# ScalarE rectifies the pair differences, GpSimd takes the rounding constant off, in the projection stage of a quantized vision block

### Which function is being tuned?

```python
xq = fake_quant(x, axis=-1)          # x: edge maps, one scale per channel
wq = fake_quant(qkv_w, axis=0)
qkv = xq @ wq.T + qkv_b              # 32 x 256 tokens, 3 x 256 outputs
q, k, v = ...                        # 16 heads of 16
attn = softmax(einsum(fake_quant(q), fake_quant(k)) * scale)
out = einsum(attn, fake_quant(v))    # per-tensor ranges: min and max of all of q, k, v
h = layernorm(x + proj(fake_quant(out)))
h = layernorm(h + moe(h))
# fake_quant: scale = (max - min)/255; q = clip(round(x/scale) + zp, 0, 255); (q - zp)*scale
```

### Which lines change?

ScalarE no longer takes MAGIC off the activations from chunk 2 on; it rectifies the pair differences, (n, 0) behind its third eviction of chunk n and (n, 1) behind the first eviction of chunk n+1. GpSimd no longer rectifies; it takes MAGIC off the activations of chunk n+2 behind the second difference of chunk n. Chunks 0 and 1 are prepared as before.

```diff
 # ScalarE
-                        def integers(n):
-                            act.wait_ge(s_xa, 2 * n + 2)
-                            if n >= 2:
-                                act.wait_ge(s_v[2 * (n % 2) + 1], n // 2)
-                            nc.scalar.activation(xr[n % 2][:, :, :], xa[:, :, :], ACT.Copy, bias=-MAGIC).then_inc(s_xr, 1)
+                        def rectified(n, q):
+                            act.wait_ge(s_dif, 2 * n + q + 1)
+                            o = over[n % 2][:, q, :, :]
+                            nc.scalar.activation(o, o, ACT.Relu).then_inc(s_over, 1)
...
-                        integers(1)
+                        act.wait_ge(s_xa, 4)
+                        nc.scalar.activation(xr[1][:, :, :], xa[:, :, :], ACT.Copy, bias=-MAGIC).then_inc(s_xr, 1)
                         for n in range(NCH):
...
                                 if m < 2 and n + 2 < NCH:
                                     rounded(n + 2, m)
-                                if m == 2 and n + 2 < NCH:
-                                    integers(n + 2)
+                                if m == 0 and n > 0:
+                                    rectified(n - 1, 1)
+                                if m == 2:
+                                    rectified(n, 0)
+                        rectified(NCH - 1, 1)
 # GpSimd
                             nc.gpsimd.tensor_tensor(o, first, second, ALU.subtract).then_inc(s_dif, 1)
-                            pool.wait_ge(s_dif, 2 * n + q + 1)
-                            nc.gpsimd.tensor_scalar(o, o, BIG, 0.0, ALU.min, ALU.max).then_inc(s_over, 1)
+
+                        def integers(n):
+                            pool.wait_ge(s_xa, 2 * n + 2)
+                            pool.wait_ge(s_v[2 * (n % 2) + 1], n // 2)
+                            nc.gpsimd.tensor_scalar(xr[n % 2][:, :, :], xa[:, :, :], 1.0, -MAGIC, ALU.mult, ALU.add).then_inc(s_xr, 1)
...
                         for n in range(NCH):
                             for q in range(2):
                                 excess(n, q)
+                            if n + 2 < NCH:
+                                integers(n + 2)
```

### Where does the old version spend its time?

How to read it: one execution, slowest core, us unless ns; L and a number is a source line. 1 busy time by engine, 2 the same in 40 slices (tenths; PEclk the granted TensorE clock), 3 DMA queues, 4 the chain that set the end, 5 groups by cost and what they waited for, 6 DMA issues and landing times. The chain is left out here.

```text
span 964.1 us, 18010 instructions; the slowest of 8 cores (959.6 to 964.1 us)
## 1 busy us (share of the span) xinstructions
PE 876.4 (91%) x6709; PEld 593.3 (62%) x6788; DVE 744.0 (77%) x1582; ACT 524.4 (54%) x671; POOL 401.5 (42%) x465
## 2 busy tenths in 40 slices
PE   4999998999908999999999999999997499999996
PEld 4989997788702444444444444444443377788775
DVE  4888887699988999999999999999994464356323
ACT  3444544788602767787778777767776122222221
POOL 3247443487743323364456443333300623223322
PEclk9999999899956999999999999999999589999999
DMA  6645551396633233323321222122100100000000
GB/s 207 214 154 174 169 166 61 132 336 249 263 134 110 73 122 123 115 80 123 126 67 54 73 78 78 47 72 76 45 6 1 45 1 1 1 1 1 22 1 23
DMA packets 35335, 92.18 MB, mean 96 GB/s; under 512 B 6576, under 2 KB 16688, under 8 KB 35120
## 3 DMA queue, kind: packets, MB, share of 16 engines
q1 hardware_dynamic: 35248, 91.03, 27.7%
HBM read 59.68 MB, written 27.26 MB: 90 GB/s over the span
## 5 line engine op out<-in xcount | busy, mean ns | idle before, releaser
L1014 DVE TENSOR_REDUCE neg_max<-pS 128x2 f32<-128x512 f32 x512 | 342.1, 685 | 25.9 <-PE pS L860 18.5
L959 ACT ACTIVATE probs<-pST,exp_scale 128x1024 f32<-128x1024 f32 x256 | 281.3, 1114 | 128.5 <-PE pST L883 124.2
L860 PE MATMUL pS<-K,Q 128*128 128x512 bf16 x435 | 171.5, 395 | 9.8 <-DVE K L1007 7.4
L897 PE MATMUL pO<-probs,V 128*32 128x256 f32 x2048 | 163.4, 391 | 3.1 <-ACT ot L966 1.5
L883 PE MATMUL pST<-qT,K 128*128 128x256 bf16 x1024 | 154.2, 274 | 8.5 <-issue 4.6
L454 PE MATMUL pc<-band_hi,gray_hi 128*128 128x260 f32 x384 | 111.3, 290 | 16.6 <-POOL gray_lo L272 13.4
L883 PEld LDWEIGHTS pST<-qT,K 128*128 128x128 bf16 x1024 | 99.8, 98 | 39.3 <-issue 3.2
L860 PEld LDWEIGHTS pS<-K,Q 128*128 128x128 bf16 x512 | 49.6, 97 | 103.7 <-DVE neg_max L1014 63.0
L454 PE MATMUL pc<-band_hi,gray_lo 128*128 128x260 f32 x384 | 110.4, 288 | 0.0
L454 PE MATMUL pc<-band_lo,gray_hi 128*128 128x260 f32 x384 | 110.4, 287 | 0.0
L1249 POOL TENSOR_TENSOR prod_lo<-raw,prod_hi 128x512 fp32r<-128x512 f32 x36 | 47.3, 1313 | 129.5 <-ACT prod_hi L1320 129.5
(11 more groups left out here) (274 smaller groups left out, 1743.2 us busy)
## 6 DMA issues: line engine op xcount, KB each, us to landing
xin<-x SPq DMA_DIRECT2D x32, 768.0 KB, 4.5
raw<-qkv_scratch SPq DMA_DIRECT2D x32, 768.0 KB, 4.4
qkv_scratch<-qk SPq DMA_DIRECT2D x16, 1024.0 KB, 5.7
qkv_scratch<-vt SPq DMA_DIRECT2D x16, 512.0 KB, 2.9
K<-k_int SPq DMA_DIRECT2D x248, 16.0 KB, 1.8
gate_raw<-gate_t SPq DMA_DIRECT2D x4, 576.0 KB, 5.4
up_raw<-up_t SPq DMA_DIRECT2D x4, 576.0 KB, 5.4
down_raw<-down_t SPq DMA_DIRECT2D x4, 576.0 KB, 5.3
```

The costliest lines, as they stand in the source:

```text
L860: nc.tensor.matmul(pS[c % 2][:, :, :], Q[r][:, g, qt * P:qt * P + P], K[r][:, g, 2 * h2:2 * h2 + 2, :], start=True, stop=True).then_inc(s_ ...
L897: last = nc.tensor.matmul(pO[32 * j:32 * j + 32, g % 2, :], V[r][:, kt, 8 * (g // 2) + 2 * j + g % 2, :], pr_[g % 2][:, j, kt, :], start=( ...
L959: nc.scalar.activation(pr_[g % 2][:, 2 * h2:2 * h2 + 2, :, :], pST[h2][:, :, :, :], ACT.Exp, scale=esc[:, 0:1]).then_inc(s_exp, 1)
L1014: nc.vector.tensor_reduce(nm[n % 2][:, qt, 4 * g + 2 * h2:4 * g + 2 * h2 + 2], pS[c % 2][:, :, :], AXX, ALU.max, negate=True).then_inc(s_r ...
```

### How long did it take before?

| | |
|---|---|
| time, median of 3 runs | 965.77 us (965.5 to 966.5) |
| profiled execution: its time / span of its slowest core | 965.85 us / 964.1 us |
| busy share of the span: PE, DVE, ACT, POOL | 91%, 77%, 54%, 42% |
| first q/k matmul of the projection stage, last one (starts) | 171.0 us, 261.9 us |
| busy in 205 to 215 us: PE, DVE, ACT, POOL | 10.00, 9.93, 8.04, 8.29 us |
| busy in 265 to 275 us: PE, DVE, ACT, POOL | 0.00, 9.93, 0.00, 4.42 us |
| TensorE's granted clock in 205 to 215, 275 to 285, 300 to 320 us | 1.00, 0.50, 0.85 |

### What was expected?

A ScalarE-GpSimd loop of 7.6 us a chunk was to replace VectorE's 6.02: first subtraction near 181 us, thirteen loops to near 280, about 10 more, stage end near 290, 12 us later; 977 us, range 970 to 984.

### Faster or slower?

The kernel now needs 2.5% more time.

| | before | after |
|---|---|---|
| time, median | 965.88 us (965.5 to 966.5) | 990.24 us (988.54 to 990.87) |
| ratio after / before | | 1.0249, interval 1.0235 to 1.0262 |
| span of the slowest core in the profiled execution | 964.1 us | 986.8 us |
| projection stage on VectorE: first `vt` reduction to the end of the last extremum | 178.41 to 277.63: 99.2 us | 177.59 to 299.98: 122.4 us |
| TensorE's first attention matmul starts | 287.14 us | 309.08 us |

The change costs 24.4 us by the medians and 22.7 us between the two profiled executions (964.1 and 986.8 us); the profiled one of the changed kernel was its fastest, so some 1.7 us stand in no trace. The stage that the change touches is 122.4 - 99.2 = 23.2 us longer. From the first attention matmul to the end of the span the two kernels take 677.0 and 677.7 us: next to nothing is lost or given back there.

A forecast was written before the change was run, and what follows sets the result against it.

The forecast's parts named there:

- the direction: Whole kernel: the change makes it slower, chance 0.90, against 0.06 for faster and 0.04 for same.
- the size: Whole kernel: 977 us predicted, range 970 to 984, with the changed stage ending 12 us later.
- VectorE sets the pace before, at 6.02 us a chunk: Stage that changes: VectorE takes 6.02 us a chunk, busy 9.93 us in 10; TensorE needs about 5.6 and waits.
- The busy sums hardly move, the order does: GpSimd loses two 0.78 us rectifications, gains about 1.25 us; ScalarE loses 1.06 us, gains two passes of about 0.6.
- A loop closes from engine to engine, slower than VectorE: Through single-buffered `xa`, rounding waits for GpSimd's last-placed subtraction, closing a ScalarE-GpSimd loop once a chunk, 7.6 us against 6.02.
- The loop takes 7.4 to 7.5 us undisturbed, 7.6 with VectorE beside it: ScalarE-GpSimd loop: eight steps plus five handovers of about 0.09 us; differences 1.3 us undisturbed, up to 1.7 beside VectorE.
- About 10 us follow the last subtraction: Stage's end: chunk 15's matmuls, its evictions and VectorE's last values and scores take about 10 us more.
- TensorE's shorter idle time may give back a microsecond: Ahead of the attention: TensorE idles less, which may give back a microsecond.
- The first subtraction on GpSimd: Start of the loop's thirteen turns on GpSimd: this subtraction should end near 181 us.

### Why the direction was right and the size was not

The main cause of the measured outcome: the change closes a loop through ScalarE and GpSimd that takes 8.3 us a chunk, where VectorE, busy without a break, had taken 6.0 us for most chunks. The activations rounded by ScalarE lie in one buffer, so the next rounding waits for the subtraction on GpSimd; that stands last in GpSimd's list, behind a difference that waits for ScalarE's fourth eviction, which stands behind a rectification that waits for the first difference. With the subtraction moved between the two differences, and nothing else, the time was 967.98 us in place of 990.24 (1.0009 of the kernel before, timed beside it); with a second buffer for the rounded activations it was 969.06 (1.0019).

Point by point:

- *VectorE sets the pace before, at 6.02 us a chunk.* VectorE is full there, so this is right in the main, but 6.02 us is not its work alone, nor every chunk's. It holds one reduction lengthened beside GpSimd, 1.79 us for 0.69. The last full chunk of the kernel before, with all four reductions at 0.68 or 0.69 us, took 4.92 us; some others took 6.4 to 7.5, and the mean from the first chunk to the last was 6.28. VectorE in the kernel before, a lengthened reduction and then that last chunk:

```profile
223.95 1.79 DVE L624 CUSTOM_DVE_ANT_1 pair_excess<-pair_excess,qk 128x512 f32<-128x512 f32 x1
...
267.71 0.68 DVE L607 CUSTOM_DVE_ANT_1 vt<-pv,v_bias 128x512 f32<-128x512 f32 x1
...
272.01 0.69 DVE L624 CUSTOM_DVE_ANT_1 pair_excess<-pair_excess,qk 128x512 f32<-128x512 f32 x1
...
272.63 0.69 DVE L607 CUSTOM_DVE_ANT_1 vt<-pv,v_bias 128x512 f32<-128x512 f32 x1
```

- *The busy sums hardly move, the order does.* Right. Busy sums would have said no change: over the whole span ScalarE has 524.4 us before and 529.6 after, GpSimd 401.5 and 401.4.
- *A loop closes from engine to engine, slower than VectorE.* Right, with its eight steps in the order that was forecast: from start to start, rounding 0.62, rectification 0.53, second eviction 0.81, difference 1.80, rectification 0.53, fourth eviction 0.82, difference 1.67, subtraction 1.52 make 8.30 us, and the next rounding starts just then.
- *The loop takes 7.4 to 7.5 us undisturbed, 7.6 with VectorE beside it.* This is the step that failed, and mostly in its last term. Undisturbed it is shorter: with VectorE's two-input reductions cut to a sixteenth the same loop took 6.97 us (the subtraction 1.05 us and not 1.25; on ScalarE an instruction lasts 0.61 to 0.72 us, but the next one starts 0.53 to 0.63 us after it, so steps and handovers together are shorter than was allowed for). The disturbance was taken as 0.1 to 0.2 us a turn and is 1.33: the differences went from 1.29 to 1.77 and 1.70 us, the subtraction from 1.05 to 1.48. The forecast quoted the mean difference of the kernel before, 1.51 us, and did not carry it through: 1.51 for both differences in place of 1.3 already makes 7.9. And the mean hides two cases. In the kernel before, one difference of a chunk took 1.68 us and the other 1.30; in the loop of the changed kernel the same chain releases VectorE's reductions and GpSimd's operations, and both differences and the subtraction met a reduction in every turn. Between GpSimd's first subtraction and its fourteenth lie thirteen turns; at 8.24 us on average and not 7.6 they are 8.3 us longer.
- *About 10 us follow the last subtraction.* It was 13.15 us (286.83 to 299.98), 3.2 us more. From 286.06 us VectorE was busy without a break until the stage was over, and three of its reductions took 1.30, 1.77 and 1.75 us where they take 0.69 alone, together 2.75 us more. This is the same term again, the delay between VectorE and GpSimd, put too low.
- *TensorE's shorter idle time may give back a microsecond.* The time did shrink, from 22 to 16 us between the last v matmul and the first attention matmul, but nothing came back: the granted clock was 0.50 (1.2 GHz) in the first 10 us of the attention in either kernel, and from there to the end the kernel after took 677.7 us and the kernel before 677.0.

Added up: the forecast put the end of the stage at 181 + 98.8 + 10 = 289.8 us. The first subtraction on GpSimd ended 1.3 us earlier than forecast (179.73), the loop took 8.3 us more and what followed it 3.2 us more, which gives the measured 299.98. Against 277.63 before that is 22.4 us later; the stage grew by 23.2, as it also began 0.8 us earlier.

The delay between the two engines shows from both sides. The difference takes 1.77 us with VectorE's two-input reductions at full width and 1.29 with them at a sixteenth; a reduction that starts while a difference is under way takes 1.77 us where it takes 0.69 alone. In the table of its specifications, the Trainium skill ("GPSIMD Engine Reference", section "1. Specifications") has GpSimd's SBUF interfaces shared with VectorE, with contention when a VectorE instruction has two SBUF inputs; the traces agree.

VectorE stood idle for 2.21 us in every chunk of the loop, and one more buffer for the rounded activations took 21 us off. The Trainium skill ("Perfetto Trace Analysis", section "Optimization Strategy") reads consistent bubbles, the same gap returning on the engine that should be full, as a possible sign of too few buffers; the gap here was of that kind.

Taken alone, with the subtraction of MAGIC left on ScalarE, rectification on ScalarE costs 0.32% (0.19% to 0.44%), at 6.54 us a chunk. The steps of ScalarE and GpSimd fill these 6.54 us, and so does VectorE with two reductions a chunk lengthened (1.22 and 1.77 us); which of the two sets the pace there is open. What the subtraction on GpSimd costs with the rectification left there as well was not tried.

### What carries over to other kernels?

Before work is moved between engines that each run a list in order, follow the waits around: take the moved operation, go back through what releases it and through what stands ahead of that in its own list, and see whether the path returns to the same operation one tile later. If it does, add up the steps; the stage takes at least the longer of that sum and the fullest engine's work, whatever the busy sums say. Price each step of such a loop with its duration under contention where another engine is released by the same chain, because a mean over steps that meet another engine's work and steps that miss it is too low. Try the order within the list or one more buffer before giving up the move.

### What did the runs show of the hardware?

- GpSimd's single-input subtraction is disturbed as well as its two-input difference: 128 x 1024 in 1.05 us alone, 1.48 beside VectorE's two-input reductions, while VectorE's reduction of `vt` with one SBUF input (1.22 us) stayed at 1.22 in all kernels.
- The mutual delay is large for both sides, VectorE's reduction 0.69 to 1.77 us and GpSimd's difference 1.29 to 1.77 us, and in the turn of the loop it falls on the one that starts second: the reduction at 197.36 us, 0.07 us ahead of a difference, kept its 0.69 us and the difference took 1.77.
- An engine without idle time may still hold waiting inside its instructions: VectorE was full in the kernel before at 6.02 us a chunk, and needed 4.92 us for its last full chunk, where no reduction was lengthened.
- In 205 to 285 us of the changed kernel TensorE had about three waits a chunk, of 0.8 us at the longest, and its granted clock was 1.00 (2.4 GHz) in every stretch.
